# A low part moved into the expert's first block, register set-up moved into the last shared block, and a last block of 202 columns

### Which function is being tuned?

```python
def _swiglu(x, w1, w2, w3):
    a = x @ w1
    return a * jax.nn.sigmoid(a) * (x @ w2) @ w3

# x: (1354, 256) float32, E = 16 experts, K = 4 per token, hidden width 1365
gate_out = x @ gate_w + routing_bias
top_v, top_i = jax.lax.top_k(gate_out, K)
chosen = jax.nn.one_hot(top_i, E, dtype=x.dtype).sum(axis=-2)
probs = jax.nn.softmax(jnp.where(chosen > 0, gate_out, NEG), axis=-1)
weights = probs * chosen
out = _swiglu(x, sw1, sw2, sw3)                     # the shared expert, every token
for e in range(E):
    out = out + _swiglu(x, w1[e], w2[e], w3[e]) * weights[..., e:e + 1]
```

### What was edited?

Three things. The low part of piece 7 is made in the expert's own first block (chunks 1 to 4 now make pieces 7 to 10) and no longer behind the last block of the expert before; its high part stays where it was. TensorE's expert registers are set up in steps during chunks 1 to 7 of the last shared block and no longer behind it. The up products of the last block, and what ScalarE and VectorE do with them, cover 202 columns and no longer 256; the second tile of the down products then has 74 rows.

```diff
--- before.py
+++ after.py
@@ -49,8 +49,7 @@
     FREED = 3
     FIRST_LOW_DVE = list(range(0, NC, 4))
     FIRST_LOW_POOL = [j for j in range(NC) if j % 4]
-    LOW_IN, LOW_END = NC - FREED - 1, 1
-    LOW_LATE = list(range(LOW_IN + LOW_END, NC))
+    LOW_IN, HIGH_END = NC - FREED - 1, 1
     EVEN, ODD = (NC + 1) // 2, NC // 2
 
 
@@ -61,6 +60,7 @@
     assert LATER == 2
     NSH = len(SHARED)
     OWN = sum(SHARED)
+    LATER_ROWS = cdiv(NTOK - OWN * P, 2) * 2
     BLOCK = WIDE * P
     NARROW = BLOCK - P // 2
 
@@ -312,9 +312,9 @@
 
 
         HIGH_AT = {j + FREED: j for j in range(LOW_IN)}
-        HIGH_LATE_AT = {i: j for i, j in enumerate(LOW_LATE)}
+        HIGH_LATE_AT = {i: j for i, j in enumerate(range(LOW_IN + HIGH_END, NC))}
         LOW_AT = {j + FREED + 1: j for j in range(LOW_IN)}
-        LOW_LATE_AT = {1 + i: j for i, j in enumerate(LOW_LATE)}
+        LOW_LATE_AT = {1 + i: j for i, j in enumerate(range(LOW_IN, NC))}
         TAKE_X = (5, 7)
         TAKE_META = NC - 1
         X_PARTS = [(0, 3), (3, 7), (7, NT)]
@@ -643,7 +643,7 @@
 
             def compute(g, t, size, e, nxt, first=False, rows_next=True, fresh=None, ending=None, last=False):
 
-                n = size * P
+                n = LATER_ROWS if last else size * P
 
                 def high(c):
 
@@ -706,7 +706,7 @@
                     high_xT(k)
                 if nxt is not None:
                     with when(ending):
-                        for j in range(LOW_IN, LOW_IN + LOW_END):
+                        for j in range(LOW_IN, LOW_IN + HIGH_END):
                             act.wait_ge(down_done, g * NC + (j + 1))
                             split_high(nxt, j)
 
@@ -1102,7 +1102,9 @@
                     dve.wait_ge(sums_in, 16)
                     dve.wait_ge(down_done, g * NC + NC)
                     for q in range(size):
-                        dve.tensor_tensor(ysb[:, q, :], ps[Y_BANK[q]][:, 0:D], xg[:, q, 0:D], ALU.add).then_inc(later_done, 1)
+                        r = min(P, n - q * P)
+                        dve.tensor_tensor(ysb[0:r, q, :], ps[Y_BANK[q]][0:r, 0:D], xg[0:r, q, 0:D], ALU.add)\
+                            .then_inc(later_done, 1)
                     return
                 for k in range(KD):
                     low_xT(g + 1, k)
@@ -1119,11 +1121,6 @@
                     for q in range(size):
                         dve.tensor_scalar(ysb[:, q, :], ps[Y_BANK[q]][:, 0:D], wcol[:, q:q + 1], None, ALU.mult)\
                             .then_inc(y_taken, 1)
-                if nxt is not None:
-                    with when(ending):
-                        for j in range(LOW_IN, LOW_IN + LOW_END):
-                            split_low(nxt, j)
-
             regs_read = []
             for g, size in enumerate(SHARED):
                 compute(g, sum(SHARED[:g]), size, None, 1 if g == NSH - 1 else None)
@@ -1405,6 +1402,8 @@
                         count(c, 1)
                     if first and c in ROUTING:
                         ROUTING[c]()
+                    if isinstance(g, int) and g == NSH - 1:
+                        prepare(c)
                     if c == 3 and isinstance(g, int) and g == NSH - 2:
                         pe.wait_ge(counts_ready, 1)
                         for i, w in enumerate(words_now):
@@ -1438,10 +1437,6 @@
 
             pe.wait_ge(z_ready, NT)
             words_now = [pe.alloc_register(f"pe_word{i}") for i in range(WORDS + 1)]
-            for g, size in enumerate(SHARED):
-                last_own = g == NSH - 1
-                compute(g, sum(SHARED[:g]), size, 0 if g == 0 else None,
-                        scattered_rows if last_own else own_rows(g + 1), last_own)
             block_no, tile_no, expert_no = (
                 pe.alloc_register("pe_block"), pe.alloc_register("pe_tile"), pe.alloc_register("pe_expert"))
             x_split_at, first_low_at = pe.alloc_register("pe_x_split_at"), pe.alloc_register("pe_first_low_at")
@@ -1450,15 +1445,10 @@
             twos_done, twos_to, twos_left = (
                 pe.alloc_register("pe_twos_done"), pe.alloc_register("pe_twos_to"), pe.alloc_register("pe_twos_left"))
             ends, shift, lowest = pe.alloc_register("pe_ends"), pe.alloc_register("pe_shift"), pe.alloc_register("pe_lowest")
-            pe.reg_mov(block_no, NSH)
-            pe.reg_mov(tile_no, OWN)
-            pe.reg_mov(expert_no, 1)
-            pe.reg_mov(x_split_at, NSH * KD + KD)
-            pe.reg_mov(first_low_at, len(FIRST_LOW_DVE) + 1)
-            pe.reg_mov(twos_done, 0)
-
             word_bits, reg_bits = DIGIT * PER_WORD, DIGIT * PER_REG
-            for r in range(REGS):
+
+            def gather_digits(r):
+
                 pe.reg_mov(digits[r], 0)
                 for i in range(WORDS):
                     at = i * word_bits - r * reg_bits
@@ -1467,12 +1457,32 @@
                     pe.reg_alu(part, words_now[i], (1 << min(word_bits, reg_bits - at)) - 1, ALU.bitwise_and)
                     pe.reg_alu(part, part, abs(at), ALU.logical_shift_left if at >= 0 else ALU.logical_shift_right)
                     pe.reg_alu(digits[r], digits[r], part, ALU.bitwise_or)
-            pe.reg_alu(kind, digits[0], 3, ALU.bitwise_and)
-            pe.reg_alu(even, kind, 1, ALU.bitwise_and)
-            pe.reg_alu(twos_to, digits[0], 2, ALU.logical_shift_right)
-            pe.reg_alu(twos_to, twos_to, (1 << (DIGIT - 2)) - 1, ALU.bitwise_and)
-            pe.reg_add(twos_to, twos_to, even)
-            pe.reg_mov(twos_left, twos_to)
+
+            def prepare(c):
+
+                if c == 1:
+                    pe.reg_mov(block_no, NSH)
+                    pe.reg_mov(tile_no, OWN)
+                    pe.reg_mov(expert_no, 1)
+                elif c == 2:
+                    pe.reg_mov(x_split_at, NSH * KD + KD)
+                    pe.reg_mov(first_low_at, len(FIRST_LOW_DVE) + 1)
+                    pe.reg_mov(twos_done, 0)
+                elif 3 <= c < 3 + REGS:
+                    gather_digits(c - 3)
+                elif c == 3 + REGS:
+                    pe.reg_alu(kind, digits[0], 3, ALU.bitwise_and)
+                    pe.reg_alu(even, kind, 1, ALU.bitwise_and)
+                    pe.reg_alu(twos_to, digits[0], 2, ALU.logical_shift_right)
+                elif c == 4 + REGS:
+                    pe.reg_alu(twos_to, twos_to, (1 << (DIGIT - 2)) - 1, ALU.bitwise_and)
+                    pe.reg_add(twos_to, twos_to, even)
+                    pe.reg_mov(twos_left, twos_to)
+
+            for g, size in enumerate(SHARED):
+                last_own = g == NSH - 1
+                compute(g, sum(SHARED[:g]), size, 0 if g == 0 else None,
+                        scattered_rows if last_own else own_rows(g + 1), last_own)
 
             def next_digit(step):
 
@@ -1571,7 +1581,7 @@
                 pass
             twos()
             compute(pe.snap(block_no, min_val=NSH, max_val=NSH + MAX_ROUTED // 2),
-                    pe.snap(tile_no, min_val=OWN, max_val=OWN + MAX_ROUTED), LATER, NEXP, None, False)
+                    pe.snap(tile_no, min_val=OWN, max_val=OWN + MAX_ROUTED), LATER, NEXP, None, False, LATER_ROWS)
 
 
 def _layout(inputs):
```

### What does the profiler show before the change?

One profiled execution on the slowest core, in us unless ns is written; L12 is line 12 of the kernel. 1 busy time (PEld: TensorE's weight loads), 2 busy tenths in 40 slices (PEclk: granted clock), 3 DMA queues, 4 the chain that ended last, 5 costly groups with the idle time before them and its releaser, 6 DMA issues.

```text
span 923.5 us, 20549 instructions
## 1 busy us (share of the span) xinstructions
PE 888.4 (96%) x6350; PEld 858.7 (93%) x6350; DVE 605.9 (66%) x1278; ACT 492.5 (53%) x968; POOL 164.4 (18%) x144
## 2 busy tenths in 40 slices
PE   6999997999989989999999999999999999999998
PEld 5888886999989989999999999999999999999997
DVE  5576769773555564468646875665778677767774
ACT  2565224333445544467545775555667666656573
POOL 2100031047700120102110111111020112102020
PEclk9999999999999999999999999999999999999999
DMA  9990322323452352137514774351477667646422
GB/s 349 317 255 1 103 70 80 129 78 110 121 169 68 86 140 49 28 96 197 147 30 118 205 194 127 85 158 36 133 203 201 158 178 198 180 128 159 125 68 78
DMA packets 65087, 123.69 MB, mean 134 GB/s; under 512 B 7330, under 2 KB 36852, under 8 KB 65020
## 3 DMA queue, kind: packets, MB, share of 16 engines
q1 hardware_dynamic: 44588, 99.52, 36.0%
q0 software_dynamic: 10064, 12.89, 7.8%
q10 hardware_dynamic: 10400, 10.83, 4.1%
HBM read 97.79 MB, written 26.60 MB: 135 GB/s over the span
## 4 chain that ended last, share of the span: by engine, by line
PE 86%; DVE 6%; issue 3%; DVEq 2%; DMA 0%; ACT 0%; SPq 0%; ACTq 0%
PE bank L1312 48%; PE bank L1323 16%; PE bank L1331 8%; PE bank L1238 6%; PE bank L1286 5%; PE bank L1267 2%; DVE xTl L902 1%; PE bank L1204 1%; DVEq L354 1%; DVE w_low L908 1%; DVE hid L1077 1%; DMA cv<-in_attn_cols 0%; DVE ysb L1120 0%; ACT hh L656 0%; PE bank L1209 0%
## 5 line engine op out<-in xcount | busy, mean ns | idle before, releaser
L1312 PE MATMUL bank<-xTh,w_high 128*128 128x256 f32 (+5 forms) x1144 | 257.4, 306 | 17.0 <-DVE hid L1077 8.4
L1312 PE MATMUL bank<-xTl,w_high 128*128 128x256 f32 (+5 forms) x1144 | 249.6, 300 | 0.5 <-DVE xTl L902 0.5
L1312 PE MATMUL bank<-xTh,w_low 128*128 128x256 f32 (+5 forms) x1144 | 249.9, 300 | 0.0
L656 ACT ACTIVATE hh<-hid 128x256 fp32r<-128x256 f32 (+3 forms) x286 | 130.6, 457 | 178.7 <-PE bank L1331 123.9
L1067 DVE TENSOR_TENSOR hl<-hid,hh 128x256 fp32r<-128x256 f32 (+3 forms) x286 | 136.0, 476 | 132.7 <-ACT hh L656 127.8
L1077 DVE TENSOR_TENSOR hid<-hid,bank 128x256 f32<-128x256 f32 (+3 forms) x286 | 134.8, 471 | 110.6 <-PE bank L1312 106.5
L1312 PEld LDWEIGHTS bank<-xTh,w_high 128*128 128x128 f32 (+1 forms) x1144 | 179.9, 187 | 23.6 <-DVE hid L1077 10.9
L511 POOL DMA_INDIRECT token_sums<-ysb,dest x51 | 91.1, 1786 | 557.4 <-DVE ysb L1120 417.4
L1312 PEld LDWEIGHTS bank<-xTl,w_high 128*128 128x128 f32 (+1 forms) x1144 | 184.2, 186 | 1.4 <-DVE xTl L902 0.9
L1312 PEld LDWEIGHTS bank<-xTh,w_low 128*128 128x128 f32 (+1 forms) x1144 | 184.8, 187 | 0.5
L908 DVE TENSOR_TENSOR w_low<-stage,w_high 128x768 fp32r<-128x768 f32 (+1 forms) x190 | 182.4, 960 | 0.1
(11 more groups left out here) (165 smaller groups left out, 578.0 us busy)
## 6 DMA issues: line engine op xcount, KB each, us to landing
stage<-in_w_ffn SPq DMA_DIRECT2D x180, 384.0 KB, 3.2
expert_inputs<-fill SPq DMA_DIRECT2D x19, 546.0 KB, 12.1
xg<-expert_inputs ACTq DMA_DIRECT2D x23, 409.5 KB
adj_sb<-in_adjT SPq DMA_DIRECT2D x1, 7744.0 KB, 24.0
stage<-in_w_ffn SPq DMA_DIRECT2D x18, 304.0 KB, 3.7
token_sums<-ysb ACTq DMA_DIRECT2D x3, 384.0 KB, 2.9
out<-token_sums SPq DMA_DIRECT2D x1, 1152.0 KB
xres<-in_x SPq DMA_DIRECT2D x2, 512.0 KB, 5.0
```

The source lines that it names most:

```text
L656: act.activation(hh[0:r, c % 2, 0:n], hid[0:r, c % 2, 0:n], ACT.Copy).then_inc(hh_ready, 1)
L1312: last = pe.matmul(ps[bank[c % 2]][0:r, 0:n], w[:, o:o + r], x[:, k, 0:n], start=(s == 0), stop=(s == len(terms) - 1))
```

### How fast was the old version?

| | |
|---|---|
| median time | 923.3 us (923.23 to 925.56) |
| the profiled execution: time, span | 925.39 us, 923.5 us |
| PE busy | 888.4 us, 96% |
| DVE busy, ACT busy | 605.9 us (66%), 492.5 us (53%) |
| chain that ended last | PE 86%, DVE 6%, issue 3% |
| w_low<-stage,w_high on DVE (L908) | x190, 182.4 us, mean 960 ns |
| bank<-node,e_sb on PE (L1286), plain float32, 257 columns | x242, 53.1 us, for 121 products |

### What was expected?

TensorE, busy 96% of the span, was taken to bound the kernel, so its standstills and streamed columns count: 923.3 - 7.4 - 3.2 - 3.2 = 909.5 us, range 904 to 941 us.

### Faster or slower?

Change in run time: -0.17%.

The changed kernel took 924.0 us (median of 20 executions, 921.98 to 925.49), the kernel before 925.8 us beside it (20 executions, 923.04 to 927.47): ratio 0.9983, 95% interval 0.9975 to 0.9991. By the ratio that is 1.6 us faster (the two medians differ by 1.8), where 13.8 us was forecast (from the 923.3 us of three executions); the time lies inside the forecast range. The profiled execution has a span of 922.3 us, against 923.5 us before.

The account below looks back on a forecast made before the run.

Parts of the forecast that it names:

- the largest piece: At expert starts, moving the split behind VectorE's early product removes most of TensorE's 12 waits (8.4 us): 7.4 us saved.
- The register set-up of TensorE: Between last shared block and first expert, thirty register operations go: 3.2 us saved of 5.7 us idle and slow stretch.
- 54 columns less in 132 products: In the last block's up matmuls, at 0.45 ns a column, 3.2 us saved, all on the chain.
- the way to 941 us: Up matmuls at 202 columns fall to the plain float32 rate, some 29 us more; chance one in three.
- room for one split per chunk: In chunks 1 to 4 VectorE can take one split per chunk, as it does in chunks 1 to 3 before.

### Why was the prediction wrong in size?

The way was right, the size was not: 13.8 us was forecast and 1.6 us came. The main cause is that a wait was priced by the instruction that stood in front of it. At a change of expert VectorE's sequencer had loop and register work that ran beside the removed instruction and ended later, so of the 7.4 us forecast for the largest piece 2.1 us came; with some twenty register operations moved off that place as well, the kernel went from 924.0 to 914.5 us. The forecast was a sum of three pieces, 7.4, 3.2 and 3.2 us; they measured 2.1 us, a loss of 1.2 us, and 1.15 us.

- TensorE waits 12 times, 8.4 us in all, for VectorE's early product, and moving the 0.95 us split (the low part of one piece of the weights) behind it was to save 7.4 us. This step failed. With the split moved, the 12 waits came to 6.5 us, and moved alone it gave 2.1 us in the stretch of the experts (time ratio 0.9968). The split had been running while VectorE's sequencer did its loop and register work; taken away, that work was left. The metadata copy, VectorE's first instruction for the new expert and the one ahead of the product, started 2.58 us after the last block's output tiles were begun instead of 2.69. Moving the decoding of the next expert's digit, register work alone, into the block made it 1.34 us, took away all 12 waits, and brought the whole change from 924.0 to 914.5 us. The idle time of VectorE in issue ahead of that copy had risen from 14.2 to 24.1 us with the split gone, and fell to 6.5 us with the decoding moved. The profile of before had the clue: 0.55 us in issue behind the split. The Trainium skill, page Perfetto Trace Analysis, section "Sequencer Loop", says that the sequencer pushes engine instructions into a queue but executes control instructions itself; the traces agree, since the register work shows as idle time of VectorE, and moving it removed 17.6 us of that.

- The register set-up of TensorE was taken to be behind the 4.24 us issue gap at 336 us, and its removal to save 3.2 us. The 3.2 us, of 5.7 us for the gap and the slow stretch behind it, were a guess that no row bears out. This step failed twice. First, the place was misread: that gap is between the first and the second expert, and it was still 4.22 us after the change. The set-up stood between the shared blocks and the first expert, a gap of 2.67 us that the profile put down to VectorE's low part; the gap went when the set-up was moved and came back when it was put back. Second, removing that gap gained nothing and cost something. ScalarE waited for the outputs of the last shared block, to store them, before it entered its own expert loop, and its first silu came 6 us later than its last split; so TensorE stood 3.81 us at the third chunk instead. Behind that wait the granted clock was 0.60 over 4 us, on work that now nothing hid. The register part alone made the kernel slower (1.0032, interval 1.0020 to 1.0045), and taking it out of the whole change took the time from 924.0 to 921.8 us. With the store given to GpSimd, ScalarE's silu came 3.7 us sooner and the kernel took 920.7 us; 1.4 us of that is the wait for the outputs, and why the issue of the store cost ScalarE 2.3 us more stays open. Located in the profiles is a loss of 1.2 to 1.3 us at the first expert; the rest of the roughly 2 to 3 us is not, though the intervals of the whole change (0.9975 to 0.9991) and of it without the register part (0.9951 to 0.9974) leave room for 1.2 us. One profile has 1.1 us more in a longer slow stretch behind the gap at 338 us, but that stretch also differs between kernels whose code there is the same, so its cause stays open.

- What fills the 4.2 us gap is open too. A hint is in the traces: in the profile of each of the eight kernels one DMA packet of the queue of kind "instruction" (q8, 0.02 MB) falls inside the gap (at 332.8 us before, at 335.0 us after), and between 345 and 845 us, where no change of expert shows such a gap, none falls in any of them. Packets of this queue also come where TensorE does not stand (at 279.5 us before), so a wait for code fits, but is not shown; no run tested it.

- 54 columns less in 132 products at 0.45 ns each were to save 3.2 us. The mechanism was right, the term was mis-sized: the last block shortened by 1.15 us. The rate was read from 384 and 256 columns. At 202 columns products with 128 weight columns started 0.112 us apart where 0.093 was forecast, and those with 88 weight columns 0.095 us apart, with the same moving data. At 256 columns both had been 0.118 us apart. That points to the loading of weights as what bounds the pace below 256 columns, since the weight columns are what differs; no run changed that alone. The Trainium skill, page TensorE: Matmul & The Clock Gate, section "Back-to-back issue gap", says that the spacing in a stream is set by weight load and product together; these two numbers agree.

- Below 256 columns the fast rate might not hold: that was the way to 941 us, and it held a third of the chances. It did not happen. The products of 202 columns started 0.095 to 0.112 us apart, no further than the 0.118 us of 256 columns. That the 924.0 us lie inside the forecast range is luck: the range reached so far up for this risk alone, and not for the two steps that failed.

- That VectorE has room for one split per chunk in chunks 1 to 4 held: no new wait appeared within the blocks.

The pieces add up: 2.1 us from the low part and 1.15 us from the columns, less 1.2 us at the first expert, is 2.1 us, and the ratio of the times gave 1.6.

### What carries over to other kernels?

Before pricing the removal of an instruction that stands in front of a wait, look for the issue time beside it: an engine instruction and the sequencer's own work ran at the same time here, and only the longer one counted. When a serial stretch of one engine is removed, look at when each of the other engines enters the same loop; the last one sets the start, and here it was held in part by a wait for a store that belonged to the block before. Check a stage by what runs in it (shapes, counts) before putting a gap down to a piece of code; the engine that the profile names as releaser can be only the last one that happened to finish.

### What did the runs show of the hardware?

Twenty or so register operations between two experts on VectorE cost at least 1.24 us each time (2.58 less 1.34), an estimate of 60 ns or more for one. A standstill of TensorE of 3.8 to 4.3 us was followed by some 3 us of slow clock: 0.61 over 3.5 us behind 4.24 us before, 0.50 over 2.9 us behind 4.22 us after, and 0.60 over 4 us behind 3.81 us; one of 1.98 us was not (1.00 over the next 5.5 us), and behind one of 2.67 us the clock was 0.95 over the first 1.5 us and then 0.50 for 3 us. So a wait can cost more than its own length: behind the one of 3.81 us the same work took 1.27 us longer (22.69 against 21.42 us), and filling a gap early only to wait longer later can lose. The 202-column products started 0.112 us apart with 128 weight columns and 0.095 us with 88, against 0.118 us at 256 columns.
